# A sandwich layer: norm and quantisation work in other steps, one exponential for two heads, k transposed into the weighted values' bank

**Profiler page.** The page is one execution under the profiler, slowest core; times in us unless marked ns, Lnnn a source line. Parts: engine busy times, 40 slices in busy tenths (PEclk is TensorE's granted clock), DMA queues, the critical chain, the costliest instruction groups (busy, mean ns, idle before and its releaser), DMA issues.

```text
span 850.5 us, 20168 instructions
## 1 busy us (share of the span) xinstructions
PE 750.3 (88%) x6547; PEld 547.1 (64%) x6547; DVE 572.3 (67%) x1107; ACT 488.1 (57%) x966; POOL 459.5 (54%) x1174
## 2 busy tenths in 40 slices
PE   4699999988999899998999889998899989998961
PEld 4476677666686566765677656866667666675541
DVE  6656753887548866588647876488755896458546
ACT  3466764665656656466656656466664666556520
POOL 4155663656555665366545656456654565556730
PEclk9689999999999999999999999999999999999985
DMA  8100000000100001000000001000010000000000
GB/s 189 38 2 13 1 2 2 1 2 2 39 0 0 0 1 38 0 0 0 26 12 0 0 0 38 0 0 0 0 38 0 0 0 1 26 2 1 1 26 12
DMA packets 16213, 10.96 MB, mean 13 GB/s; under 512 B 1630, under 2 KB 15454, under 8 KB 16072
## 3 DMA queue, kind: packets, MB, share of 16 engines
q1 hardware_dynamic: 15510, 8.67, 3.8%
q0 software_dynamic: 640, 1.61, 1.0%
HBM read 8.18 MB, written 2.10 MB: 12 GB/s over the span
## 4 chain that ended last, share of the span: by engine, by line
PE 49%; DVE 27%; issue 11%; ACT 10%; DVEq 1%; SPq 1%; POOL 1%; DMA 1%; ACTq 0%; POOLq 0%
PE ps_scores L806 13%; PE ps_work L859 7%; PE ps_work L752 6%; PE ps_work L754 4%; PE ps_work L753 4%; DVE k_lo L1137 4%; PE ps_work L844 4%; PE ps_heads L821 4%; ACT probs L574 4%; PE ps_work L833 3%; PE ps_work L831 2%; DVE tmp L1066 2%; DVE u_sb L1066 2%; DVE v_sb L1103 2%; DVE xln L1066 2%
## 5 line engine op out<-in xcount | busy, mean ns | idle before, releaser
L477 POOL TENSOR_SCALAR_AFFINE_SELECT probs<-probs 128x128 f32<-128x128 f32 (+1 forms) x512 | 143.4, 312 | 311.4 <-ACT probs L574 310.8
L574 ACT ACTIVATE probs<-ps_scores,key_bias 128x512 f32<-128x512 f32 (+2 forms) x384 | 215.8, 615 | 118.4 <-PE ps_scores L806 113.0
L501 POOL TENSOR_TENSOR added<-added,probs 128x258 f32<-128x258 f32 (+2 forms) x384 | 167.0, 442 | 20.1
L821 PE MATMUL ps_heads<-probs,v_sb 128*64 128x512 f32 (+4 forms) x1280 | 158.1, 391 | 0.4 <-POOL probs L477 0.4
L821 PEld LDWEIGHTS ps_heads<-probs,v_sb 128*64 128x64 f32 x1280 | 82.3, 137 | 81.8 <-issue 71.0
L491 POOL TENSOR_TENSOR added<-probs 128x386 f32<-128x386 f32 x128 | 112.5, 901 | 0.0
L597 ACT ACTIVATE r_s<-ps_work 128x512 f32<-128x512 f32 x64 | 38.3, 599 | 117.6 <-PE ps_work L833 117.6
L806 PE MATMUL ps_scores<-q_hi,k_hi 64*128 64x512 f32 (+4 forms) x640 | 105.0, 324 | 0.1
L1109 DVE TENSOR_REDUCE ss<-sq 128x16 f32<-128x1024 f32 x64 | 77.9, 1217 | 26.3 <-ACT sq L586 26.3
L806 PE MATMUL ps_scores<-q_lo,k_hi 64*128 64x512 f32 (+4 forms) x640 | 93.9, 289 | 0.0
L806 PE MATMUL ps_scores<-q_hi,k_lo 64*128 64x512 f32 (+4 forms) x640 | 93.8, 289 | 0.0
(11 more groups left out here) (142 smaller groups left out, 1451.2 us busy)
## 6 DMA issues: line engine op xcount, KB each, us to landing
x_in<-in_L_attn_x_dram SPq DMA_DIRECT2D x8, 256.0 KB, 3.0
x<-in_L_attn_x_dram SPq DMA_DIRECT2D x8, 256.0 KB, 3.0
out_dram<-g_s SPq DMA_DIRECT2D x8, 256.0 KB, 2.4
heads<-in_L_attn_Wkv_dram SPq DMA_DIRECT2D x2, 512.0 KB, 5.6
k_rows<-in_krows_dram POOLq DMA_DIRECT2D x2, 469.8 KB, 11.4
heads<-in_L_attn_Wq_dram SPq DMA_DIRECT2D x1, 512.0 KB, 8.1
wout_sb<-in_L_attn_Wout_dram SPq DMA_DIRECT2D x1, 512.0 KB, 6.9
k_rows<-in_krows_dram POOLq DMA_DIRECT2D x2, 156.6 KB, 7.2
```

The lines of the kernel that those rows point to most:

```text
L477: last = pool.affine_select(out=tk, in_=tk, compare_op=ALU.is_ge, fill=0.0, base=0, pattern=[[1, width]], channel_multiplier=-1)
L501: pool.tensor_tensor(a[:, at:], a[:, at:], p[:, PCOL[kt]:PCOL[kt] + QN[kt]], ALU.add) \
L574: act.activation(probs[v % 2][half][:, p0:p0 + CW[j]], ps_scores[:, k % 4, 0:CW[j]], ACT.Exp, bias=key_bias[:, 2 * v + half:2 * v + half + ...
L821: mm = pe.matmul(ps_heads[HALF[half], Q0[kt]:], v_sb[:, kt, h0:h0 + DH], probs[u % 2][half][:, PCOL[kt]:PCOL[kt] + QN[kt]], start=(kt == 0 ...
```

**Old kernel.**

| | before |
|---|---|
| median of 3 runs | 846.8 us (846.04 to 849.25) |
| profiled execution | 852.11 us, span 850.5 us |
| TensorE matmul (PE) busy | 750.3 us, 88% |
| TensorE weight load (PEld) busy | 547.1 us, 64% |
| VectorE (DVE) busy | 572.3 us, 67% |
| ScalarE (ACT) busy | 488.1 us, 57% |
| GpSimd (POOL) busy | 459.5 us, 54% |
| mean granted TensorE clock | 0.968 of full speed |

**Reference program.**

```python
def reference(x, norm_g, norm_b, Wq, Wkv, q_scale, k_scale, null_kv, Wout, weight, bias):
    x = x + layernorm(attention(layernorm(x)))
    x = x + layernorm(ffn(layernorm(x)))
    return x

def attention(x):
    xn = layernorm(x) * norm_g + norm_b
    q = heads(xn @ Wq)
    k, v = split(x @ Wkv)                    # heads; two null keys and values go in front
    q, k = l2norm(q) * q_scale, l2norm(k) * k_scale
    sim = (q @ k.T) * 8.0 - slope[h] * abs(j - i)
    sim = where(j > i, -inf, sim)
    return (softmax(sim) @ v) @ Wout

def ffn(x):                                  # blocks of 32 of a row share a scale
    xd = nearest_fp6(x / scale) * scale      # scale = max(abs(block)) / 7.5
    return xd @ quantised(weight).T + bias
```

**Modification.**

- The transposes of k go to `ps_heads` instead of `ps_work`, and stand in the step right behind those of q, ahead of the projection. They wait until the heads of the pair two before have been multiplied out of that bank (`heads_free`), and `weigh` waits until k has been split.
- One exponential takes both heads of a pair (two neighbouring banks). The bias by key, an operand of the exponential before, comes as two more rows of the scores' last product (39 rows become 41).
- The multiplication of the heads closes step u for pair u-1; before, it opened step u+1.
- The first norm of the next batch moves from steps 1 and 2 to steps 0 and 1 (with its scaling `prep_xn` behind the output projection of step 1), the norm behind the attention from step 3 to 2, the start of the quantisation from 4 to 3, its end from 5 to 6. Both transposes of x are in step 4.
- In step 6 the quantised x is transposed ahead of the sums.
- Four of the five plain copies of value tiles that VectorE made per batch go to ScalarE.

```diff
-PAD = 2 * KT + (KT - 1) * (128 // GROUP - 1)
+KEY_ROW = 2 * KT + (KT - 1) * (128 // GROUP - 1)
+PAD = KEY_ROW + 2
...
-MIDDLE = {0: [("v0", 2)], 1: [("y", 0)], 2: [("v1", 0)], 3: [("v1", 2)], 4: [("v1", 4)], 5: [("xT", 1)], 6: [("xd", 0)],
+MIDDLE = {0: [("v0", 2)], 1: [("y", 0)], 2: [("v1", 0)], 3: [("v1", 2)], 4: [("xT", 0)], 6: [("xd", 0)],
           7: [("v0", 0)]}
-LATE = {0: [("v0", 3)], 1: [("y", 1)], 2: [("v1", 1)], 3: [("v1", 3)], 4: [("xT", 0)], 6: [("f", 0)], 7: [("v0", 1)]}
-END = {0: [("v0", 4)]}
+LATE = {0: [("v0", 3)], 1: [("y", 1)], 2: [("v1", 1)], 3: [("v1", 3)], 4: [("xT", 1)], 6: [("f", 0)], 7: [("v0", 1)]}
+END = {0: [("v0", 4)], 3: [("v1", 4)]}
+
+
+def on_scalar(what, t):
+
+    return what in ("u0", "v0", "v1") and t > 0 and (what, t) != ("v0", 3)
...
             def exps(c, u, j):
 
                 p0, v = PCOL[CHUNKS[j][0]], u % PAIRS
-                for half in range(2):
-                    k = (u * NC + j) * 2 + half
-                    act.wait_ge(scored, c.b * (PAIRS * 2 * NC) + k + 1)
-                    if j == 0 and half == 0 and c.behind(u - 2):
-
-                        act.wait_ge(work_filled[TURN], c.n("sum", u - 2) + 1)
-                    act.activation(probs[v % 2][half][:, p0:p0 + CW[j]], ps_scores[:, k % 4, 0:CW[j]], ACT.Exp,
-                                   bias=key_bias[:, 2 * v + half:2 * v + half + 1]).then_inc(exped, 1)
+                k = (u * NC + j) * 2
+                act.wait_ge(scored, c.b * (PAIRS * 2 * NC) + k + 2)
+                if j == 0 and c.behind(u - 2):
+
+                    act.wait_ge(work_filled[TURN], c.n("sum", u - 2) + 1)
+                act.activation(probs_sb[v % 2][:, :, p0:p0 + CW[j]], ps_scores[:, k % 4:k % 4 + 2, 0:CW[j]], ACT.Exp) \
+                    .then_inc(exped, 2)
...
                         exps(c, u - 1, 2)
                     if c.ahead(u + 1):
                         high_q(c, u + 1)
+                    if c.ahead(u + 2):
+                        high_k(c, u + 2)
                     if c.ahead(group_of(u)[1]):
                         squares(c, u)
                     exps(c, u, 0)
                     if c.ahead(group_of(u)[1]):
                         roots(c, u)
-                    if c.ahead(u + 2):
-                        high_k(c, u + 2)
+                    if u in (2, 3, 7) and not c.first:
+                        rstd_of(fvar_ready, (c.b - 1) * 3 + (2, 3, 7).index(u), fvar, flnv, fvar_ln, frstd, frstd_ready)
                     exps(c, u, 1)
                     if c.last and u == PAIRS - 1:
                         exps(c, u, 2)
                     if c.behind(u - 1):
                         root_sum(c, u - 1)
                     evacuate_work(c, c.place(MIDDLE, u))
-                    if u in (1, 2) and not c.last:
-                        rstd_of(var_ready, (c.b + 1) * 2 + u - 1, var, lnv, var_ln, rstd, rstd_ready)
-                    if u in (2, 3, 7) and not c.first:
-                        rstd_of(fvar_ready, (c.b - 1) * 3 + (2, 3, 7).index(u), fvar, flnv, fvar_ln, frstd, frstd_ready)
-                    if u == 4 and not c.last:
-                        evacuate_work(c, c.place(LATE, u))
+                    evacuate_work(c, c.place(LATE, u))
+                    evacuate_work(c, c.place(END, u))
+                    if u in (0, 1) and not c.last:
+                        rstd_of(var_ready, (c.b + 1) * 2 + u, var, lnv, var_ln, rstd, rstd_ready)
...
-                transposes(use_work(c, what, v), lambda t: src[:, t, col:col + 128], filled(c, what, v))
+                if what == "qT":
+                    transposes(use_work(c, what, v), lambda t: src[:, t, col:col + 128], work_filled[TURN])
+                else:
+                    transposes(ps_heads, lambda t: src[:, t, col:col + 128], k_turned)
+
+            def heads_free(c, v):
+
+                if isinstance(c, Prologue) and v == PAIRS:
+                    pe.wait_ge(null_ready, 2)
+                elif isinstance(c, Prologue) or c.first and v < 4:
+                    pe.wait_ge(k_split, c.pair(v))
+                else:
+                    pe.wait_ge(headed, c.pair(v - 3))
...
                 pe.wait_ge(masked, 2 * k + 2)
                 if c.behind(u - 1):
                     pe.wait_ge(headed, k)
+                if c.ahead(u + 3):
+                    pe.wait_ge(k_split, k + 4)
...
                 for u in STEPS:
                     if c.ahead(u + 1):
                         turn(c, "qT", u + 1)
+                    if c.ahead(u + 2):
+                        heads_free(c, u + 2)
+                        turn(c, "kT", u + 2)
                     if c.ahead(group_of(u)[1]):
                         if u == 6:
                             x_turned(c)
                         project(c, u)
                     scores(c, u, 0)
                     scores(c, u, 1)
-                    if c.ahead(u + 2):
-                        turn(c, "kT", u + 2)
                     if c.behind(u - 1):
                         weigh(c, u - 1)
                     if c.last and u == PAIRS - 1:
                         scores(c, u, 2)
+                    if u == 6:
+                        fill(c, c.place(MIDDLE, u))
                     if c.behind(u - 1):
                         sums(c, u - 1)
                     if c.first and u == 0:
                         pe.wait_ge(w_low, 3)
                         pe.wait_ge(late_in, 16 * N_LATE)
-                    fill(c, c.place(MIDDLE, u))
+                    if u != 6:
+                        fill(c, c.place(MIDDLE, u))
                     if c.ahead(group_of(u)[1]):
                         pe.wait_ge(work_evacuated[0], c.tok(u) + 1)
...
-                src = fetch(c, "kT", v)
+                dve.wait_ge(k_turned, c.pair(v) + 1)
                 dve.wait_ge(k_high, c.pair(v) + 1)
-                dve.tensor_tensor(k_lo[:, u, mid], src, k_hi[:, u, mid], ALU.subtract).then_inc(evacuated(c, "kT", v), 1)
+                dve.tensor_tensor(k_lo[:, u, mid], ps_heads[:], k_hi[:, u, mid], ALU.subtract).then_inc(k_split, 1)
...
-                    if c.behind(u - 2):
-                        finish_heads(c, u - 2)
                     if c.ahead(u + 1):
                         split_q(c, u + 1)
+                    if c.ahead(u + 2):
+                        split_k(c, u + 2)
                     if c.ahead(group_of(u)[1]):
                         reduce_squares(c, u)
                         normalise(c, u)
-                    if c.ahead(u + 2):
-                        split_k(c, u + 2)
                     if not c.last:
+                        if u == 0:
+                            prep_stats(c.b + 1)
                         if u == 1:
-                            prep_stats(c.b + 1)
+                            prep_xln(c.b + 1)
+                    if not c.first:
                         if u == 2:
-                            prep_xln(c.b + 1)
-                    if c.first:
-                        if u == 4:
-                            quantise_scale(wf_sb[:], 128)
-                        if u == 5:
-                            quantise_round(128)
-                    if not c.first:
+                            finish_x1(c.b - 1)
                         if u == 3:
-                            finish_x1(c.b - 1)
-                        if u == 4:
                             start_xd(c.b - 1)
-                        if u == 5:
-                            quantise_round(N)
-                    evacuate(c, c.place(MIDDLE, u), True)
+                    elif u == 3:
+                        quantise_scale(wf_sb[:], 128)
+                    width = 128 if c.first else N
+                    if u == 4:
+                        quantise_step(width)
+                    if u == 5:
+                        quantise_round(width)
+                        quantise_ties(width)
+                    if u == 6:
+                        quantise_end(width, wd_ready if c.first else xd_ready)
+                    evacuate(c, c.place(MIDDLE, u))
                     evacuate(c, c.place(LATE, u))
-                    if not c.last and u == 2:
+                    evacuate(c, c.place(END, u))
+                    if not c.last and u == 1:
                         prep_xn(c.b + 1)
-                    if u == 4:
-                        quantise_step(128 if c.first else N)
-                    if u == 5 and c.first:
-                        quantise_ties(128, wd_ready)
-                    elif u == 5:
-                        quantise_ties(N, xd_ready)
-                    evacuate(c, c.place(END, u))
+                    if c.behind(u - 1):
+                        finish_heads(c, u - 1)
...
+    by_key = ((keys % 128 - 64) * slopes[:, None].astype(np.float64)).astype(np.float32)
+    key_high = (by_key.view(np.uint32) + 2048 & 0xFFFFF000).astype(np.uint32).view(np.float32)
+    for n, part in enumerate((key_high, by_key - key_high)):
+        for half in range(2):
```

(54 more changed lines are left out.)

**Predicted.** TensorE was taken to end the time, stopping mostly for VectorE. New stops of 60 us less 44 us of removed waits gave +16 us, shaded to +13 us: 860 us predicted, range 830 to 876.

**Outcome.** Run time went up by 5.2%.

| | before | after |
|---|---|---|
| median | 848.0 us (4 runs) | 893.3 us (4 runs, 887.1 to 898.2) |
| ratio to before, 95% interval | | 1.0525 (1.0449 to 1.0601) |
| span of the profiled execution | 850.5 us | 885.5 us |
| one batch of the loop, heads to heads | 100.0 us | 106.0 us |

The change makes the kernel 5.3% slower. Six batches in the loop at 6 us each make up the 35 us between the two spans, so a batch in the middle shows what the profile holds. The medians lie 45 us apart: the profiled run of the change is its fastest (887.1 us, mean clock 0.941), and the other three, without a profile, show 0.928 to 0.935. Two windows of one batch follow, before and after: length of the window, busy us of each engine with the number of instructions, granted clock, DMA share and GB/s.

A forecast was written before the change was run, and what follows sets the result against it.

The forecast's parts named there:

- The stop behind the output projection: TensorE, transpose of k: waits for heads that VectorE multiplies only after the second layer norm's 1.32 us; stop of 2.4 us.
- behind the linear layer: TensorE, transpose of k: q turned at 510.43, the heads' product ends at 511.78; stop of 1.3 us.
- The stops in the other long steps: Three more steps where the heads' product stands behind 4 to 5 us of norm or quantisation; 1.3 to 2 us each.
- 1 us for the quantised x: TensorE: estimated added wait because the quantised x is wanted ahead of the sums; 1 us.
- 8.5 us per batch in all, 60 us over seven: Total of the added TensorE waits: about 8.5 us per batch, seven batches, 60 us.
- The credit of 44 us for waits that go: TensorE waits taken away or thinned: at most 35.1 us, plus an estimated 9 us for the transposes of x.
- 35 us of waits for value tiles and for the splits of q and k: TensorE waits: 16.0 us for value tiles, 10.8 for q's split, 8.3 for k's split; at most 35.1 us won.
- the waits for the transposes of x: TensorE: transposes of x no longer follow the quantisation; an estimated 9 us won.
- The sum: Whole kernel: +60 us of new stops less 44 us of removed waits, +16 us, shaded to +13 us.
- The rival: Product comes before TensorE asks for k in most long steps; 17 us stop stays, 27 won, 820 us; faster at all: 0.31.

**Why the prediction was right in direction and wrong in size.**

Main cause: the transpose of k waits, ahead of the projection, until VectorE has multiplied the heads of an earlier pair out of the same bank, which VectorE does last in a step. TensorE stood 65.6 us for that in the profiled execution. With k put back behind the scores in its old bank, and all else of the change kept, the kernel took 825.0 us against 893.3 with the change and 846.4 before; with k's new place alone, in the kernel before, it took 974.9 us; with the projection put ahead of that wait it took 843.4 us.

- **The stop behind the output projection, forecast at 2.4 us.** Right: TensorE stopped 2.13 us there, behind the second norm, and 1.29 us behind the linear layer, forecast at 1.3 us.
- **The stops in the other long steps, estimated at 1.3 to 2 us each, and 1 us for the quantised x; 8.5 us per batch in all, 60 us over seven.** This is the first step that failed. They were 1.55, 1.82 and 2.73 us, and 1.82 us for the quantised x, so that a batch has 11.3 us of stops. The terms themselves add up to 8.6 to 10.7 us, so that 8.5 lay below its own estimate. Over the profiled execution the two kinds of stops are 76.5 us: 65.6 for the heads and 10.9 for the quantised x (27.6, less one wait of 16.7 that both kernels have).
- **The credit of 44 us for waits that go.** Right: outside these stops TensorE idled 46 us less (100.2 us before; 130.3 after, of which 76.5 are these stops). 35 us of waits for value tiles and for the splits of q and k shrank to some 8 us, and the waits for the transposes of x left the list. With k put back, all that remains of the change gained 21 us net. The merged exponential, the moved norms and the value copies were not run apart.
- **The sum, which put TensorE's own work at no change.** This is the second step that failed. Behind three of the five stops ahead of k the granted clock fell; behind two of them the transposes of k and the projection took 3.6 us in place of 2.1. In a batch of the loop TensorE was busy 2.1 us longer than before, and 2.7 us longer than with k put back, where the clock stayed at 1.00. Over the whole profiled execution it was busy 4.9 us longer (755.2 us against 750.3). Then 76.5 of stops, less 46.4 of waits, and 4.9 make the 35 us between the two profiled spans, where the forecast's 60 less 44 made 16: the stops were the larger miss. Why the medians are 10 us further apart than the spans stays open; the three runs without a profile, 892.7 to 898.2 us, had the lower mean clocks (0.928 to 0.935 against 0.941).
- **The rival, that VectorE's lighter steps would bring the heads in time (820 us).** It fell: 65.6 us of waits for the heads. Its time is nearly what the change reaches without k's new place.

What stays open is the clock's share in the whole time. Filling three stops per batch with spare matmuls kept the clock at 1.00 and made two steps 1.55 and 1.38 us shorter, but the kernel took 902.2 us: a new stop of about 3 us came up at each turn of the loop, and the step with it took 15.3 us in place of 11.0 in the batch read. A second filling, with fewer but longer matmuls, took 915.8 us, with the same new stop and a filling that outlasted the stop. With the heads multiplied ahead of the second norm's scaling the kernel took 881.8 us; the clock then held behind the first two stops of the batch read and fell behind the next two, one of which it had passed at 1.00 before.

The Trainium skill ("TensorE: Matmul & The Clock Gate", Part 1) says that the slow clock is the default state and that activity releases it; the trace agrees as far as in the batches read the clock fell only behind stops. It also shows that the length of the one stop does not decide: behind 1.55 us the clock was 0.55, behind 1.82 us it was 1.00 in the same batch, and 0.72 behind the same 1.82 us in the kernel with filled stops. With the heads multiplied earlier, k was turned at full speed behind 1.57 us and at about half behind 1.82 us.

**What to carry to other kernels.**

When a write into a bank is moved ahead in an engine's order, look up what the releasing engine does last in that step: the wait moves to the head of everything that stands behind it. Put work that needs nothing from the late engine ahead of such a wait; here, projecting first won 50 us with the same banks. Price a stop of TensorE in an otherwise dense stretch above its length, since the matmuls behind it can run at half the clock: here 7.3 us more of idle time in a batch went with 2.7 us of slower matmuls. Do not count on winning that price back by shortening one stop, since the clock can then fall behind another, as it did when the heads were multiplied earlier.

**What the runs showed of the hardware that was not expected.**

With some dozens of matmuls added to TensorE's loop, a stop of 2.7 to 3.2 us came up at the turn of the loop, which no other engine released. With it the traffic of an instruction queue rose. DMA queue rows (packets, MB, share) of the changed kernel, and of the one with filled stops:

```profile
q8 instruction: 20, 0.33, 0.1%
```

```profile
q8 instruction: 66, 1.08, 0.5%
```

It was the same 66 packets with 16 narrow matmuls per stop and with 4 wide ones, which ran as 8. In one batch of the kernel with 16 (448 to 554 us) the queue moved 8 packets, and in one of the changed kernel (439.9 to 545.9 us) none. That the loop's instructions are fetched anew at each turn is the reading, not shown by itself. The Trainium skill ("Runtime: NRT & Kernel Launch", Instruction fetch mechanics) says that a taken branch whose target is not in the engine's instruction window has to wait for its fetch. The rise of that queue's traffic together with the stop, 14.5 us over five turns, fits it; the kernels without the filling show neither.
